# Staging the output weights through device memory, four high tiles, and a moved normalization pass in an RWKV and expert block

### What is the reference?

```python
mod = (_silu(L0_c) @ L0_wmod).reshape(L0_c.shape[0], 6, 1, -1)
sa, ca, ga, sb, cb, gb = (mod[:, 0], mod[:, 1], mod[:, 2], mod[:, 3], mod[:, 4], mod[:, 5])
ga = (2 * (ga >= 0) - 1) * jnp.maximum(jnp.abs(ga), 0.25)
...
h = _layernorm(x, axis=-1) * (1 + ca) + sa
# inside _L0_attn_ref, on h:
xn = _layernorm(x, ln_gamma, ln_beta)
k = jnp.einsum('btc,dc->btd', xn, Wk)
v = jnp.einsum('btc,dc->btd', xn, Wv)
r = jnp.einsum('btc,dc->btd', xn, Wr)
kv = k * v
weighted_kv = kv * jnp.power(td[None, None, :], t_idx)
csum = jnp.cumsum(weighted_kv, axis=1)
shifted = jnp.concatenate([jnp.zeros((B, 1, C), dtype=x.dtype), csum[:, :-1]], axis=1)
wkv = tf * kv + td * shifted
out = jnp.einsum('btc,dc->btd', jax.nn.sigmoid(r) * wkv, Wo)
...
x = x + ga * out
h = _layernorm(x, axis=-1) * (1 + cb) + sb
# two expert groups on h, top two of 32 each, SwiGLU, added to x with gate gb
```

### What does the change do?

A quarter of Wo is now staged in every step, for the batch after: job 5 of each step loads a quarter of Wo, GpSimd scales it with the next batch's `ga`, and both parts are stored to the new `wo_d`; in the first step of the next batch, once the last output product with the old weights is done, eight loads bring them to `woh` and `wol`. The first batch's Wo is scaled and split by GpSimd and ScalarE at the start of the first step, with `h2` as its buffer. There are four `shigh` tiles, not two, and four semaphores for their stores. To make room, `cs` (the scan's output) has two tiles, not four, and ScalarE keeps each chunk's last column in `cr`, from which VectorE takes the next step's start. In VectorE's step, the first pass over `hb` (`norm_front` part 1) goes ahead of `topk`, and the low part of job 8 goes from before chunk 3 to behind `split_x`.

```diff
-WO_PART = {5: 0, 6: 1, 7: 2, 8: 3}
-SPLITS = JOBS - len(WO_PART)
+WO_AT = 5
+SPLITS = JOBS - 4
...
+def is_wo(j):
+
+    return j % PER_STEP == WO_AT
...
+    wo_d = nc.dram_tensor("wo_d", ((B + 1) * 2 * C, C), F32, kind="Internal").ap()
...
-        cs = sb("cs", [P, KC, TT + 1])
+        cs = sb("cs", [P, 2, TT + 1])
+        cr = sb("cr", [P, KC])
...
-        shigh = sb("shigh", [P, 2, C], F32R)
+        shigh = sb("shigh", [P, 4, C], F32R)
...
-        stg_out = [sem("stg_out0"), sem("stg_out1")]
+        stg_out = [sem(f"stg_out{i}") for i in range(4)]
...
             def stage_out(b, j):
 
                 gate(sp, (low_of(j), lows(b, j)))
-                if j not in WO_PART:
+                if is_wo(j):
+                    k = j // PER_STEP
+                    places = [wo_d[bass.ds((b + 1) * (2 * C) + half * C + k * P, P), :] for half in range(2)]
+                else:
                     _, _, rows, part = split_at(b, j)
-                    for col, tile in zip(PARTS[part], (shigh[:, j % 2].bitcast(F32), sraw[:, j % 4])):
-                        sp.dma_start(wsp_d[rows, col:col + C], tile).then_inc(stg_out[j % 2], 16)
+                    places = [wsp_d[rows, col:col + C] for col in PARTS[part]]
+                for place_, tile in zip(places, (shigh[:, j % 4].bitcast(F32), sraw[:, j % 4])):
+                    sp.dma_start(place_, tile).then_inc(stg_out[j % 4], 16)
...
-                gate(sp, (low_of(j - 4), lows(b, j - 4)), (stg_out[j % 2], jout(b, j - 4)))
-                if j in WO_PART:
-                    k = WO_PART[j]
+                gate(sp, (low_of(j - 4), lows(b, j - 4)), (stg_out[j % 4], jout(b, j - 4)))
+                if is_wo(j):
+                    k = j // PER_STEP
...
+            def load_wo(b, k):
+                for half, tile in enumerate((woh, wol)):
+                    sp.dma_start(tile[:, k, :].bitcast(F32), wo_d[bass.ds(b * (2 * C) + half * C + k * P, P), :]
+                                 ).then_inc(wo_in, 16)
...
                 if not (first and s == 0):
                     store_x1(b, s - 1)
+                if s == 0 and not first:
+                    gate(sp, (stg_out[1], jout(b, 25 - JOBS)), (stg_out[3], jout(b, 35 - JOBS)), (out_done, cnt(b, -1, 4, 4)))
+                    load_wo(b, 0)
                 turn(5)
...
                 for i in range(6, PER_STEP):
+                    if s == 0 and not first and i < 9:
+                        load_wo(b, i - 5)
                     turn(i)
...
                 if s == 1:
-                    pe.wait_ge(low_of(7), lows(b, 7))
-                    pe.wait_ge(low_of(8), lows(b, 8))
+                    if isinstance(b, int) and b == 0:
+                        pe.wait_ge(wo0_hi, 4)
+                        pe.wait_ge(wo0_lo, 4)
+                    else:
+                        gate(pe, (wo_in, b * 128))
...
             def hi(b, s, dc):
                 act.wait_ge(s_ready, cnt(b, s, 4, dc + 1))
+                wait(act, carry, cnt(b, s, 4, dc + 1))
+                nc.scalar.copy(cr[:, dc:dc + 1], cs[:, dc % 2, TT:TT + 1]).then_inc(carried, 1)
...
             def stage_hi(b, j):
                 act.wait_ge(stg_in[j % 4], jin(b, j))
-                if j in WO_PART:
-                    act.wait_ge(wo_scaled, 4 * b + (WO_PART[j] + 1))
-                    wait(act, out_done, cnt(b, -1, 4, 4))
-                    dst = woh[:, WO_PART[j], :]
-                else:
-                    wait(act, stg_out[j % 2], jout(b, j - 2))
-                    dst = shigh[:, j % 2]
-                nc.scalar.copy(dst, sraw[:, j % 4]).then_inc(stg_hi, 1)
+                if is_wo(j):
+                    act.wait_ge(wo_scaled, 4 * b + (j // PER_STEP + 1))
+                nc.scalar.copy(shigh[:, j % 4], sraw[:, j % 4]).then_inc(stg_hi, 1)
...
+            def first_wo():
+                pool.wait_ge(ga_in, 16)
+                pool.wait_ge(wo0_in, 16)
+                for k in range(KC):
+                    nc.gpsimd.tensor_tensor(h2[:, k, :], h2[:, k, :], mod[:, GA, :], ALU.mult).then_inc(wo0_scaled, 1)
+                for k in range(KC):
+                    pool.wait_ge(wo0_hi, k + 1)
+                    nc.gpsimd.tensor_tensor(wol[:, k, :], h2[:, k, :], woh[:, k, :].bitcast(F32),
+                                            ALU.subtract).then_inc(wo0_lo, 1)
...
-                if s == 0:
-                    scale_wo(b, 5)
-                    scale_wo(b, 6)
+                scale_wo(b, s)
                 if old:
                     scatter(b, s - 2, 0, 8)
-                if s == 0:
-                    scale_wo(b, 7)
                 stage_lo(b, at + 6)
-                if s == 0:
-                    scale_wo(b, 8)
...
-                wait(dve, wkv_ready, cnt(b, s - 1, 4, dc + 1))
+                wait(dve, wkv_ready, cnt(b, s, 4, dc - 1))
+                wait(dve, carried, cnt(b, s, 4, dc - 1))
...
             def step(b, s, first):
+                norm_front(b, s + 1, 1)
                 if not (first and s < 2):
                     topk(b, s - 2)
-                norm_front(b, s + 1, 1)
                 chunk(b, s, 0)
...
                 chunk(b, s, 1)
                 chunk(b, s, 2)
-                stage_lo(b, s * PER_STEP + 8)
                 chunk(b, s, 3)
                 split_x(b, s)
+                stage_lo(b, s * PER_STEP + 8)
```

More of the change, by code:

```diff
@@ L82 @@
 DVE_LOW = (1, 5, 8)
-WO_PART = {5: 0, 6: 1, 7: 2, 8: 3}
-SPLITS = JOBS - len(WO_PART)
+WO_AT = 5
+SPLITS = JOBS - 4
+def is_wo(j):
+    return j % PER_STEP == WO_AT
 def split_no(j):
-    return j if j < 5 else j - len(WO_PART)
+    return j - j // PER_STEP - (j % PER_STEP > WO_AT)
 def jn(b, j, per, k):
@@ L108, in jout @@
     row, at = (0, j) if j >= 0 else (-1, j + JOBS)
-    n = row * (SPLITS // 2) + sum(i not in WO_PART for i in range(at % 2, at + 1, 2))
+    n = row * (JOBS // 4) + at // 4 + 1
     if isinstance(b, int):
-        return (b * (SPLITS // 2) + n) * 32
-    return b * (SPLITS // 2 * 32) + n * 32
+        return (b * (JOBS // 4) + n) * 32
+    return b * (JOBS // 4 * 32) + n * 32
 def lows(b, j):
@@ L168, in stage_a @@
     sidx, pairs = L["sidx"], L["pairs"]
-    xf, mod_d, h2g_d, list_d, wsp_d = L["xf"], L["mod_d"], L["h2g_d"], L["list_d"], L["wsp_d"]
+    xf, mod_d, h2g_d, list_d, wsp_d, wo_d = (L[n] for n in ("xf", "mod_d", "h2g_d", "list_d", "wsp_d", "wo_d"))
     ROWS = L["ROWS"]
@@ L266, in stage_a @@
         kv_ready, carry, wk_ready, scan = sem("kv_ready"), sem("carry"), sem("wk_ready"), sem("scan")
+        carried = sem("carried")
         wkv_ready = sem("wkv_ready")
@@ L274, in stage_a @@
         slot_ready, id_ready, w_ready = sem("slot_ready"), sem("id_ready"), sem("w_ready")
-        wo_scaled = sem("wo_scaled")
+        wo_scaled, wo_in = sem("wo_scaled"), sem("wo_in")
+        wo0_in, wo0_scaled, wo0_hi, wo0_lo = sem("wo0_in"), sem("wo0_scaled"), sem("wo0_hi"), sem("wo0_lo")
         low_pool, low_dve = sem("low_pool"), sem("low_dve")
@@ L386, in step @@
                 turn(2)
+                if s == 0:
+                    if first:
+                        sp.wait_ge(wo0_scaled, 4)
+                    else:
+                        gate(sp, (wo_scaled, 4 * b))
+                    load_mod((b + 1) % B, GA, 1, ga_in)
                 if s == 2:
-                    gate(sp, (wo_scaled, 4 * b + 4), (h_ready, cnt(b, 3, 4, 4)))
+                    gate(sp, (h_ready, cnt(b, 3, 4, 4)))
                     load_mod((b + 1) % B, CA1, 2, modf_in)
-                    load_mod((b + 1) % B, GA, 1, ga_in)
                 turn(3)
@@ L408, in _ @@
             load_mod(0, GA, 1, ga_in)
+            sp.dma_start(h2[:], L["wo"].rearrange("(k p) c -> p k c", p=P)).then_inc(wo0_in, 16)
             stage_in(0, 0)
@@ L431, in _ @@
             sp.wait_ge(gb_out, 16 * 16 * B)
-            for par in range(2):
-                sp.wait_ge(stg_out[par], 32 * SPLITS // 2 * B)
+            for i in range(4):
+                sp.wait_ge(stg_out[i], 32 * JOBS // 4 * B)
             for par in range(2):
@@ L438, in _ @@
             sp.wait_ge(ga_in, 16 * (B + 1))
+            sp.wait_ge(wo_in, 128 * (B - 1))
+            sp.wait_ge(wo0_in, 16)
             for i in range(4):
@@ L570, in stage_hi @@
                 act.wait_ge(stg_in[j % 4], jin(b, j))
-                if j in WO_PART:
-                    act.wait_ge(wo_scaled, 4 * b + (WO_PART[j] + 1))
-                    wait(act, out_done, cnt(b, -1, 4, 4))
-                    dst = woh[:, WO_PART[j], :]
-                else:
-                    wait(act, stg_out[j % 2], jout(b, j - 2))
-                    dst = shigh[:, j % 2]
-                nc.scalar.copy(dst, sraw[:, j % 4]).then_inc(stg_hi, 1)
+                if is_wo(j):
[3 more added lines that the diff above has]
+                for k in range(KC):
+                    act.wait_ge(wo0_scaled, k + 1)
+                    nc.scalar.copy(woh[:, k, :], h2[:, k, :]).then_inc(wo0_hi, 1)
             def soften(b, s):
```

(39 more changed lines are left out.)

### Where does the old version spend its time?

One profiled execution on the slowest core, in us unless ns is written; L12 is line 12 of the kernel. 1 busy time (PEld: TensorE's weight loads), 2 busy tenths in 40 slices (PEclk: granted clock), 3 DMA queues, 4 the chain that ended last, 5 costly groups with the idle time before them and its releaser, 6 DMA issues.

```text
span 5061.7 us, 89797 instructions
## 1 busy us (share of the span) xinstructions
PE 4632.8 (92%) x22649; PEld 3840.9 (76%) x22649; DVE 2949.6 (58%) x5789; ACT 1837.6 (36%) x4670; POOL 2831.6 (56%) x2304
## 2 busy tenths in 40 slices
PE   6988888989898888498989998999999999999998
PEld 4877777777777777377777776888788888888887
DVE  5888787778787878444444443444344444444443
ACT  2555455545554545132322222332222222222222
POOL 2566666666666666544444544555455555555554
PEclk8999999989999999699999999999999999999999
DMA  6656565656565656589999988999989889898887
GB/s 247 221 186 205 178 201 180 210 168 203 179 211 179 204 180 205 200 229 286 278 280 255 285 258 279 252 276 256 276 232 248 238 226 261 236 242 213 221 230 192
DMA packets 434625, 1152.46 MB, mean 228 GB/s; under 512 B 59361, under 2 KB 59362, under 8 KB 415666
## 3 DMA queue, kind: packets, MB, share of 16 engines
q0 software_dynamic: 182512, 454.27, 37.8%
q1 hardware_dynamic: 231106, 619.79, 35.3%
q10 hardware_dynamic: 20736, 75.51, 4.0%
HBM read 719.35 MB, written 463.57 MB: 234 GB/s over the span
## 4 chain that ended last, share of the span: by engine, by line
PE 35%; DMA 17%; issue 4%; POOL 2%; DVE 1%; POOLq 0%; SPq 0%; DVEq 0%; ACT 0%
DMA out<-c_yo,c_idx 16%; PE ps L1376 10%; PE ps L1378 10%; PE ps L1377 10%; PE ps L1385 3%; PE ps L1404 2%; POOL out L1367 1%; POOL c_xg L1334 1%; DVE c_yo L1631 0%; POOLq L1359 0%; DMA c_wt<-wsp_d 0%; POOL list_d L1339 0%; DMA c_lists<-list_d,c_rowu 0%; DMA list_d<-pairs,sidx 0%; DVE c_xl L1619 0%
## 5 line engine op out<-in xcount | busy, mean ns | idle before, releaser
L1367 POOL DMA_INDIRECT out<-c_yo,c_idx x576 | 919.6, 1597 | 935.1 <-DMA out<-c_yo,c_idx 513.6
L1376 PE MATMUL ps<-c_wt,c_xh 128*128 128x512 f32 x2304 | 964.7, 419 | 24.3 <-issue 17.2
L1378 PE MATMUL ps<-c_wt,c_xl 128*128 128x512 f32 x2304 | 910.1, 395 | 0.0
L1377 PE MATMUL ps<-c_wt,c_xh 128*128 128x512 f32 x2304 | 904.2, 392 | 0.0
L1334 POOL DMA_INDIRECT c_xg<-h2g_d,c_idx x576 | 563.5, 978 | 503.4 <-DVE c_yo L1631 395.0
L1615 DVE TENSOR_TENSOR c_hh<-ps,c_sil 128x256 f32<-128x256 f32 x576 | 244.1, 424 | 912.2 <-ACT c_sil L1458 911.9
L1631 DVE SCALAR_TENSOR_TENSOR c_yo<-ps,c_wc,c_xg 128x512 f32<-128x512 f32 x576 | 432.4, 751 | 538.2 <-PE ps L1378 269.6
L1463 ACT CAST c_xh<-ps 128x512 fp32r<-128x512 f32 x576 | 337.1, 585 | 962.2 <-PE ps L1385 962.1
L758 POOL DMA_INDIRECT list_d<-pairs,sidx x496 | 544.6, 1098 | 194.9 <-issue 129.0
L1458 ACT ACTIVATE c_sil<-ps 128x256 f32<-128x256 f32 x576 | 221.3, 384 | 1176.2 <-PE ps L1378 1176.2
L446 PE MATMUL ps<-xTh,wTh 128*128 128x512 f32 x1536 | 617.3, 402 | 32.1 <-issue 17.4
(11 more groups left out here) (210 smaller groups left out, 7994.5 us busy)
## 6 DMA issues: line engine op xcount, KB each, us to landing
c_wt<-wsp_d SPq DMA_DIRECT2D x69, 2048.0 KB, 11.3
sraw<-wex SPq DMA_DIRECT2D x290, 256.0 KB, 3.0
wsp_d<-shigh SPq DMA_DIRECT2D x288, 256.0 KB
wsp_d<-sraw SPq DMA_DIRECT2D x288, 256.0 KB
c_wt<-wsp_d SPq DMA_DIRECT2D x69, 1024.0 KB, 12.5
xin<-x SPq DMA_DIRECT2D x34, 1024.0 KB, 6.4
h2g_d<-mod_d SPq DMA_DIRECT2D x128, 256.0 KB, 5.1
out<-xin SPq DMA_DIRECT2D x32, 1024.0 KB, 4.7
```

What stands on the lines that cost most here:

```text
L1367: nc.gpsimd.indirect_dma_start(out=out, out_offset=bass.IndirectOffsetOnAxis(ap=idx[:, n:n + 1], axis=0), in_=yo[:, n % 4, :], in_offset=N ...
L1376: nc.tensor.matmul(o, lh, rh, start=first, stop=False)
L1377: nc.tensor.matmul(o, lh, rl, start=False, stop=False)
L1378: return nc.tensor.matmul(o, ll, rh, start=False, stop=last)
```

### How long did it take before?

| what | value |
| --- | --- |
| median of 3 runs (lowest to highest) | 5073.76 us (5073.57 to 5085.22) |
| the profiled execution's own time | 5063.42 us |
| its span in the profile | 5061.7 us |
| busy in the span: PE, DVE, ACT, POOL | 4632.8, 2949.6, 1837.6, 2831.6 us |
| 400 to 1952 us (inside `stage_a`): PE busy | 1377.34 of 1552 us |
| the same: DVE, ACT, POOL busy | 1224.19, 781.53, 1033.01 us |
| the same: granted clock of PE, DMA share, rate | 0.92, 0.60, 191 GB/s |
| 2220 to 5062 us (`stage_c`): PE busy, granted clock | 2729.64 of 2842 us, 0.98 |

### Did it help?

The kernel now needs 4.1% less time.

The changed kernel takes 4867.58 us (median; 4864.36 to 4875.69 in four runs), the kernel before beside it 5079.49 us. The ratio is 0.9585, with a 95% interval of 0.9565 to 0.9605: 212 us or 4.1% faster.

What follows compares the result with a forecast made beforehand. It took TensorE as the first stage's busiest engine, idle for VectorE's scan: 6.1 us times 32 steps, 194 us, less a tenth and about 5 us for the first step, leaves about 170 us: 4902 us, range 4862 to 4968.

Steps and rivals of the forecast that it cites:

- The link that the prediction had wrong: First stage: with the low-part subtraction behind the fourth chunk and the split of x, even a late tile no longer stops the scan.
- The wait that was counted in full: First stage: the transposes' wait for VectorE's scan, 6.1 us a step, 194 us in 32 steps, less a tenth.
- the first step of a batch: First stage: steps that still wait, where eight loads of Wo join the queue; the main reason for the tenth taken off.
- The clock, for which nothing was counted: First stage: TensorE's granted clock, 0.92, should gain a little; nothing was counted for it.
- The way to slower: First stage: Wo's extra 31 MB makes ScalarE wait for loads as for stores; about 5115 us; slower by over 0.3%: 0.04.

### Why was the prediction right in its direction and its range, and where its path and its sum were not?

The prediction said 4902 us, 4862 to 4968, faster with a chance of 0.93; the kernel takes 4867.58 us. The direction and the place (the transposes' wait for the fourth chunk's scan in the first stage) were right. One link of the path was wrong, the gain was 212 us where about 170 were forecast, and two terms of the sum were mis-sized in opposite directions.

**The main cause** is the four high tiles: with two tiles put back and all else of the change kept, the kernel took 5020.64 us, so with all the rest in place they are worth 153 of the 212 us. With two tiles ScalarE's cast of a job stands for the store of the job two before it, 10.83 us in one step of that kernel. ScalarE's later work waits behind the cast, the fourth chunk's biased k among it (the k projection with its bias added, with which VectorE starts the chunk). VectorE's chunk and its scan wait for that k, and TensorE's transposes wait for the bank that the scan frees.

**The link that the prediction had wrong** is the one from the cast to the scan. It saw the two ends, ScalarE's stand for the store and TensorE's for the scan, but let a late cast reach the scan only through the low-part subtraction on VectorE, and said that with the subtraction behind the fourth chunk even a late tile no longer stops the scan. It still does, through k. In the kernel before, ScalarE biased that k right behind the cast that the subtraction stood for:

```profile
1030.01 0.62 ACT L578 CAST shigh<-sraw 128x512 fp32r<-128x512 f32 x1 [8.79 <-DMA wsp_d<-sraw]
...
1033.81 0.61 ACT L578 CAST shigh<-sraw 128x512 fp32r<-128x512 f32 x1
1034.33 0.68 ACT L555 ACTIVATE aa<-ps,bias 128x512 f32<-128x512 f32 x1
```

The k was done at 1035.0 us, and the chunk started at 1037.4, when the subtraction was done: the subtraction's place cost 2.4 us of that step, and k itself came late, in ScalarE's order behind a cast that had stood 8.79 us for a store. With the subtraction alone moved, VectorE stood 175.5 us for k between 400 and 1800 us, which it had not done before. In the changed kernel it stood 9.27 us for k in a step in which ScalarE had stood for a product of GpSimd and for a load, and 4.52 us in an ordinary step.

**The subtraction moved behind the fourth chunk** was rightly read as the other half of the pair: with it alone put back the kernel took 4950.12 us, 82.5 us more, since VectorE then stands 6.41 us before the subtraction and runs it for 2.96 us ahead of the scan in one step. Moved alone in the kernel before, it brought only 46 us, as VectorE then stands before the chunk instead. The parts help each other, so their single worths do not add up to 212 us: the tiles bring 108 us without the two moves on VectorE and 153 with them, and the two moves bring 79 us with two tiles and 123 with four. Four tiles without Wo's new way were not tried. With two tiles Wo's new stores are one more thing that the casts stand for (167.3 of 474.5 us between 400 and 1800 us with only the two tiles put back), so part of the 153 us may take away a cost that the change itself brought.

**The wait that was counted in full, 6.1 us times 32 steps (194 us) less a tenth, about 175 us, was mis-sized.** In the whole first stage the transposes waited 182.1 us for the scan, so the 194 were more than there was, and the wait fell to 56.5 us, by 125.6, not by 175. What was left out is that ScalarE's wait does not go away with the store: it stands for the load of the next tile instead, 255.3 us between 400 and 1880 us (279.5 for the store before, 400 to 2080), while the core moves 235 GB/s between 400 and 1800 us, for 192 before. The prediction named the load and called it earlier, which holds only in part. It was right that the first step of a batch keeps most: in those seven steps the transposes wait 2.85 to 5.45 us, 28.0 us together, half of the 56.5.

**The clock, for which nothing was counted, was worth about 67 us.** Work of TensorE in the first stage that did not change is shorter by that much: the transposes by 29.9 us, the logits by 27.8, projections and output products by 9.2. In the kernel before, a long stand for the scan was followed by transposes and logits at a granted clock of 0.50 (1.2 GHz); in the changed kernel the same work after a short stand runs at 1.00. Here 125.6 us less of waiting came with 67 us less of busy time. That is no fixed share: with the subtraction alone moved, the transposes waited 71 us less than before, yet they and the logits together were busy 13 us longer (288.1 us against 274.9). The two errors, about 50 us too much and 67 too little, nearly cancel, which is luck; the other waits before TensorE's products (12 us less before the projections) add to the gain.

**The pass over hb ahead of the top two** was worth 37 us (4904.54 us with it put back). The prediction gave it a place and no term of its own. It does not act by the transposes' wait, which stayed the same without it (87.2 us against 86.6 in all). What grew without it were the logits (151.4 us against 137.1), the projections (1832.3 against 1824.0) and the idle time before them (by 9 us); why stays open.

**Wo spread over the steps** wins nothing by itself: alone but for the smaller scan tile that makes room for the change, with two high tiles and the old order, the kernel took 5099.43 us, 20 us slower (ratio 1.0045, 1.0028 to 1.0062). Its use may be that it lets the casts go through the high tiles in every step, without the waits for scaled Wo in a batch's first; whether the change without it would be faster yet was not tried.

**The way to slower**, loads waited for as long as stores with nothing won, came half true: ScalarE does stand for loads nearly as long as it stood for stores. But in most steps that wait no longer held up the scan: in 17 of the 26 steps between 400 and 1880 us the fourth chunk's scan came 6.8 to 7.9 us after the third chunk, where it had come 10.9 to 14.1 us after it in every step read of the kernel before. So the time went down all the same.

### What carries over to other kernels?

When an engine that works in order stands for a store to free a buffer, look at what is queued behind it: here a cast for a staging job held up the bias that a scan, and then TensorE, waited for, and two more buffers brought 153 us with the better order in place. Where the work is a chain across engines, put the side jobs behind the piece that the busiest engine waits for; more buffers and a better order brought more together than apart. When a recurring idle stretch of TensorE goes away, look at the granted clock of the work behind it as well as at the stretch itself, in the trace of the very change: here it gave 67 us with the whole change and nothing with the subtraction's move alone.

### What did the runs show that was not expected?

The clock gave back half as much again as the idle time, though not in every variant: 32 logits products took 6.93 us after a stand of 6.36 us in the kernel before, and 3.68 us after a stand of 1.75 us in the changed one. And the total of an engine's waits said little of what they cost: between 400 and 1800 us ScalarE stood 236.5 us for stores in the kernel before, 474.5 us (307.2 and 167.3) in the changed kernel with two tiles put back, and 253.9 us for loads in the changed kernel. The first and the last are nearly alike and lie 212 us apart, the second stands twice as long as the first and is 59 us faster; what mattered was which work stood behind the wait.
